# The experts' beginning laid into the first attention's last steps, and gates with tokens as rows

## The chip, the cores and the metric

The kernel runs on one core of a Trainium2 chip. The metric is the device time of one execution in microseconds, the median of several runs. TensorE's granted clock is given as a share of full speed: 1.00 is 2.4 GHz, 0.50 is 1.2 GHz.

## The reference

Two transformer layers over x of 16 sequences, 128 tokens of 128 numbers each, all in float32: cross-attention to a context, a mixture of experts, a second cross-attention (causal), and a feed-forward with quantised weights and activations. Each takes a layer norm of x and adds its result to x. What matters here is the second step:

```
t = xn * rsqrt(mean(xn * xn) + eps) * norm_weight        # xn: layer norm of x
tokens = t.reshape(2048, 128)
gate_logits = tokens @ gate_w.T                          # 8 experts
gate_scores, expert_idx = top_k(gate_logits, 2)
routing_weights = softmax(gate_scores)
combine[token, expert] += routing_weights
for each expert: acc += combine[:, e] * (gelu(tokens @ W1.T + B1) @ W2.T + B2)
return xn + acc
```

All eight experts are computed for every token, and their outputs are weighted by `combine`, which is zero for six of them. The second attention's keys and values come from the same context as the first's and do not depend on the experts.

## The kernel before

Every engine has its own program, in order, and the engines meet at semaphores. Five parts follow one another: `context` (projections for the first attention), `attention` of layer 0, `experts`, `attention` of layer 1, `ternary_ffn`. B = 16 sequences are the tiles of 128 tokens; they form NG = 4 groups of G = 4 (GT = 512 tokens). There are E = 8 experts with two halves (M = 2) of hidden size 128 each.

**Attention** is a pipeline over steps b. In one step TensorE takes up to four sequences at different depths: scores of b+2, shifted scores of b, the product with the values of b-1 (line 1052), the projection of b-2. In the last steps, B-1, B and B+1, there are no new scores, and TensorE waits for a chain: ScalarE copies the sums (`copy_sums`, line 1268), TensorE turns them back (`turn_back`, line 1077), VectorE normalises (lines 1196, 1198), TensorE turns the output (`turn_output`, line 1083), ScalarE copies it (`copy_output`, line 1280), TensorE projects (`project`, line 1087), VectorE adds to x (`residual`, line 1203).

**Work of the next part between the steps.** `experts` gives each engine's program as a generator. From step B-2 on, attention calls `next(beside)` at the end of each step, four times (after B-2, B-1, B and B+1), and the generator runs to its next `yield`. Before the change TensorE's and ScalarE's generators of `experts` yield four times with nothing between, so all their work comes after the attention. VectorE's and GpSimd's also start after it.

**The experts' tokens.** GpSimd (groups 0 to 2, `normalise_group`, lines 377 and 380) and VectorE (group 3, line 365) write normalised tokens `tk`. TensorE turns four tiles of a group (`turn_tokens`, line 1619), ScalarE copies them to `tok_t`, scaled by the norm's weight (`copy_tokens`, line 1756). `tok_t` then has the model's numbers as partitions and tokens as columns. The PSUM banks that `experts` uses were the attention's: the two for turned tokens (`ps_q`, `ps_c`) and those for the hidden layer (`ps_h`) belong to the scores, `ps_ym` to the shifted scores, `ps_g` to the sums and turned maxima, `ps_b` to the output. Its waits at the start are for these.

**The gate before** (line 1627) is one product per group with `gate_w` as weights (8 columns) and 512 tokens moving; the result stands with experts as partitions, in `ps_ym`. ScalarE copies it (line 1763) and TensorE turns 16 tiles of 8x128 (`turn_logits`, line 1634) to have tokens as partitions. VectorE then takes the two best per token in a chain of small instructions (from line 1496), ScalarE gives one Exp (line 1787), and `comb` is the weights. `c_g` (line 1541) is the copy of a group's weights.

**The experts' products** of a group: `hidden(g, e)` is two products with 512 columns (line 1642), `activate` the two Gelu (line 1771), `out(g, e)` eight products with the hidden tile as weights (line 1652), and VectorE adds four tiles to x, each scaled by its column of `c_g` (line 1552). `hidden(g, e + 1)` stands ahead of `out(g, e)`. In the first group TensorE also computes the second attention's keys and values (`context_group`, lines 1607 and 1610), which ScalarE copies away (`copy_context`); `turn_weights` turns `c_g` for `bias`. `h_ready`, `y_read`, `k_copied` and `v_ready` keep PSUM and SBUF tiles from being overwritten early. ScalarE's functions need their table loaded: Exp and Gelu are in different tables, and a load stands ahead of the first instruction that needs one.

Before the change the order on TensorE is: turns 0 and 1, hidden(0, 0), gates 0 and 1, turns 2 and 3, gates 2 and 3, turn_logits, hidden(0, 1), context 0, out(0, 0), and so on, with contexts 1 to 3 after out(0, 3) to out(0, 5).

Of the kernel before, what the change touches and what calls it, by code (L numbers as in the profile page):

```python
# [1389 lines left out]
def experts(nc, t, c):  # L1390
# [6 lines left out]
    with ExitStack() as ph:  # L1397
# [3 lines left out]
        def sem(name):  # L1401
            return ph.enter_context(nc.semaphore(name))
# [15 lines left out]
        lg_t = c["probs"][0:E, 0]  # L1418
# [9 lines left out]
        x_added, rank_ready, lg_done, lg_ready = sem("x_added"), sem("rank_ready"), sem("lg_done"), sem("lg_ready")  # L1428
# [49 lines left out]
        def on_vector(dve, ahead):  # L1478
# [15 lines left out]
            dve.wait_ge(g_done, 1)  # L1494
# [106 lines left out]
        def on_tensor(pe, ahead):  # L1601
            for b in range(B - 2, B + 2):
                yield
# [18 lines left out]
            def gate(g):  # L1622

                pe.wait_ge(tok_ready, g + 1)

                wait(pe, lg_ready, g - 1)
                pe.matmul(ps_y[0:E, g % 2, :], gate_w[:], tok_t[:, g * GT:(g + 1) * GT], start=True, stop=True)\  # L1627
                  .then_inc(lg_done, 1)

            def turn_logits(g):  # L1630
                pe.wait_ge(lg_ready, g + 1)
                for j in range(G):
                    b = g * G + j
                    last = pe.transpose(ps_g[:, b * E:(b + 1) * E], lg_t[:, g, j * P:(j + 1) * P], ident[0:E, 0:E])
                return last
# [36 lines left out]

            pe.wait_ge(c["max_done"][0], 2 * B)
            pe.wait_ge(c["exp_done"][0], NQ * B)
            pe.wait_ge(c["ot_ready"][0], B)
            pe.wait_ge(c["x_ready"][0], B)
            pe.wait_ge(c["gate_in"], 16 * 4)
            turn_tokens(0)
            turn_tokens(1)
            pe.wait_ge(tok_ready, 1)  # L1680
            pe.wait_ge(c["expert_in"][0], 16 * 4)
            hidden(0, 0)
            gate(0)
            gate(1)
            turn_tokens(2)
            turn_tokens(3)
            gate(2)
            gate(3)
            for g in range(NG):
                last = turn_logits(g)  # L1690
            last.then_inc(g_done, 1)

            def group(g, first=False):
                if not first:
                    hidden(g, 0)
                for e in range(E):
                    if first and e + 1 == 2:
                        pe.wait_ge(c["expert_in"][1], 16 * 2 * (E - 2))
                    if e + 1 < E:
                        hidden(g, e + 1)  # L1700
                    if first and e == 0:
                        context_group(0)
                    if first and e == 5:

                        pe.wait_ge(wsum_ready, 3)
                        pe.wait_ge(b_read, 1)
                        pe.matmul(ps_b[:, 0:3], c["ones"][:], wsum[:], start=True, stop=True).then_inc(sums_done, 1)
                    if e == 2:
                        if first:

                            pe.wait_ge(v_ready, 1)
                        turn_weights(g)
                    if e == 3:
                        bias(g)
                    if isinstance(g, int) and g == NG - 1 and E - 3 <= e:
                        next(ahead)
                    out(g, e)
                    if first and 3 <= e < 3 + NG - 1:
                        if e == 3:

                            pe.wait_ge(ct_ready, 1)

                        pe.wait_ge(k_copied, 2 * (e - 2))
                        pe.wait_ge(v_ready, e - 2)
                        context_group(e - 2)
                    if not first:
                        if e == 3:

                            queries.turn(pe, g - 1, ps_c[:])
                        if e == 4:  # L1730
                            queries.project(pe, g - 1, ps_q[:])
# [10 lines left out]
        def on_scalar(act):  # L1742
            for b in range(B - 2, B + 2):
                yield
# [14 lines left out]
            act.wait_ge(c["pv_done"][0], (B - 1) * NQ)  # L1759

            def copy_logits(g):
                act.wait_ge(lg_done, g + 1)
                act.activation(lg_t[:, g], ps_y[0:E, g % 2, :], ACT.Copy).then_inc(lg_ready, 1)

# [8 lines left out]

            act.wait_ge(c["gate_in"], 16 * 4)
            copy_tokens(0)
            copy_tokens(1)
            activate(0, 0)
            copy_logits(0)
            copy_logits(1)
            copy_tokens(2)  # L1780
            copy_tokens(3)
            copy_logits(2)
            copy_logits(3)
            activate(0, 1)
# [4 lines left out]
            def group(g, first=False):  # L1789
                for e in range(E):  # L1790
                    if not (first and e < 2):
                        activate(g, e)
                    if e == 2:
                        act.wait_ge(ct_done, g + 1)
                        wait(act, b_done, g)
                        act.activation(c_t[:], ps_c[0:E, :], ACT.Copy).then_inc(ct_ready, 1)
                    if first and 4 <= e < 4 + NG - 1:
                        copy_context(e - 3)
# [346 lines left out]
```

## Time and profile before

| | |
|---|---|
| median of 3 runs | 388.64 us |
| the runs | 388.64, 388.12, 391.62 us |
| the profiled execution: its time | 392.01 us |
| its span, first to last instruction | 390.3 us |
| mean granted clock | 0.924 |
| TensorE matmuls busy | 328.7 us (84%) |
| VectorE busy | 264.0 us (68%) |
| ScalarE busy | 218.1 us (56%) |
| GpSimd busy | 129.6 us (33%) |

The profile page's times of instructions are those of the one profiled execution, from the start of its span; the time of an execution has 1.7 us more around the span. Matmuls are pipelined: the busy time of one is longer than the distance to the next. PE stands for TensorE's matmuls, PEld for its loads of weights, DVE for VectorE, ACT for ScalarE, POOL for GpSimd, SP for SyncE, which issues transfers.

### The profile page before, as it was taken

What the parts mean: (1) busy time and instruction counts of PE and PEld (TensorE: products, weight loads), DVE (VectorE), ACT (ScalarE), POOL (GpSimd) and SP (SyncE); (2) the same over time, 40 slices, a digit from 0 to 9 for tenths busy, and PEclk for the clock granted to TensorE, in tenths of its full rate; (3) what the DMA queues carried; (4) which work ended last, traced back from release to release, by engine and by line L of the source; (5) the groups of instructions that cost most, each with busy time, mean ns of one, the idle gap of its engine ahead of it and who ended that gap; (6) DMA issues with size and microseconds to landing.
All of it is one profiled execution on the core that took longest, in us unless ns stands there. A gap on an engine that the chain in (4) does not pass through costs nothing.

```text
span 390.3 us, 9359 instructions
## 1 busy us (share of the span) xinstructions
PE 328.7 (84%) x3286; PEld 242.5 (62%) x3290; DVE 264.0 (68%) x725; ACT 218.1 (56%) x441; POOL 129.6 (33%) x211
## 2 busy tenths in 40 slices
PE   2676699999979999999999999986988887737754
PEld 0353578887753677767767767765777676524533
DVE  6666768989846553574444353496799999568894
ACT  2234247777846736334344433443877677946884
POOL 7425443143641102110110101107576576512332
PEclk9969579999997999999999999996999999966797
DMA  6657885545078801560153020024344440000011
GB/s 184 175 131 188 197 216 157 162 140 171 9 207 137 169 5 31 115 126 2 39 158 92 0 41 2 0 43 125 118 147 149 127 146 8 3 0 8 23 39 41
DMA packets 60284, 37.39 MB, mean 96 GB/s; under 512 B 46780, under 2 KB 54740, under 8 KB 60244
## 3 DMA queue, kind: packets, MB, share of 16 engines
q1 hardware_dynamic: 51732, 34.15, 33.6%
q10 hardware_dynamic: 8512, 2.71, 2.9%
q8 instruction: 25, 0.41, 0.5%
q14 instruction: 15, 0.12, 0.1%
HBM read 24.60 MB, written 9.44 MB: 87 GB/s over the span
## 4 chain that ended last, share of the span: by engine, by line
PE 60%; DVE 22%; ACT 5%; DMA 4%; issue 4%; SPq 3%; ACTq 1%; DVEq 0%
PE ps_ym L1652 15%; PE ps_h L1642 15%; DVE negs L1178 8%; PE ps_vn L1052 5%; PE ps_s L1016 4%; PE ps_e L1034 4%; DMA x_all<-in_x 3%; PE ps_oy L1087 2%; DVE gu L1908 2%; DVE negs L1186 1%; PE ps_oy L1077 1%; SPq L195 1%; DMA q_rows<-neg_t 1%; PE ps_b L1669 1%; PE ps_ym L1627 1%
## 5 line engine op out<-in xcount | busy, mean ns | idle before, releaser
L1178 DVE TENSOR_REDUCE negs<-ps_s 128x8 f32<-128x1024 f32 x64 | 77.7, 1219 | 12.1 <-PE ps_s L1016 11.5
L1263 ACT ACTIVATE probs<-ps_e 128x512 f32<-128x512 f32 x128 | 69.7, 595 | 12.1 <-PE ps_e L1034 10.7
L1552 DVE SCALAR_TENSOR_TENSOR x_all<-ps_ym,c_g,x_all 128x128 f32<-128x128 f32 (+1 forms) x128 | 36.0, 345 | 58.4 <-PE ps_ym L1652 54.8
L1652 PEld LDWEIGHTS ps_ym<-w,hid 128*128 128x128 f32 x512 | 60.7, 192 | 8.2 <-issue 6.5
L1771 ACT ACTIVATE hid<-ps_h,b 128x512 f32<-128x512 f32 x64 | 43.2, 684 | 36.5 <-PE ps_h L1642 35.0
L1642 PE MATMUL ps_h<-tok_t,w 128*128 128x512 f32 (+1 forms) x128 | 62.5, 612 | 0.0
L1652 PE MATMUL ps_ym<-w,hid 128*128 128x128 f32 x512 | 62.5, 276 | 0.0
L1034 PE MATMUL ps_e<-q_rows,k_rows 76*128 76x128 bf16 x512 | 44.7, 227 | 1.2 <-DMA q_rows<-neg_t 0.5
L1016 PE MATMUL ps_s<-k_rows,q_rows 72*128 72x128 bf16 (+1 forms) x512 | 42.8, 232 | 3.3 <-DVE rest L763 1.9
L1034 PEld LDWEIGHTS ps_e<-q_rows,k_rows 76*128 76x128 bf16 x512 | 35.7, 102 | 6.1 <-issue 2.0
L1016 PEld LDWEIGHTS ps_s<-k_rows,q_rows 72*128 72x128 bf16 (+1 forms) x512 | 34.3, 104 | 6.8 <-issue 5.2
L1345 POOL TENSOR_SCALAR_AFFINE_SELECT probs<-probs 128x512 f32<-128x512 f32 x48 | 29.8, 637 | 19.6 <-ACT probs L1263 18.4
L1052 PE MATMUL ps_vn<-probs,v_aug 128*32 128x128 f32 x1024 | 36.3, 285 | 0.0
L1642 PEld LDWEIGHTS ps_h<-tok_t,w 128*128 128x128 f32 x128 | 22.6, 195 | 20.2 <-issue 14.9
L1052 PEld LDWEIGHTS ps_vn<-probs,v_aug 128*32 128x32 f32 x1024 | 27.1, 113 | 4.4 <-issue 0.7
L1337 POOL TENSOR_TENSOR v_aug<-v_all,zero 128x128 f32<-128x128 f32 x32 | 14.6, 457 | 35.8 <-PE ps_vn L1052 35.5
L1268 ACT ACTIVATE o_t<-ps_vn 128x256 f32<-128x256 f32 x32 | 12.3, 384 | 18.3 <-PE ps_vn L1052 18.3
L257 POOL TENSOR_TENSOR q_rstd<-q_vareps,half 128x4 f32<-128x4 f32 x4 | 4.0, 1010 | 52.0 <-DVE q_vareps L130 52.0
L2047 PE MATMUL ps_tf<-ident,gr 128*128 128x128 f32 x64 | 11.8, 314 | 11.0 <-ACT gr L1986 11.0
L1062 PE MATMUL ps_vn<-identb,negs 128*128 128x128 bf16 x31 | 7.2, 234 | 15.2 <-DVE negs L1189 13.6
L1275 ACT ACTIVATE neg_t<-ps_vn 48x128 bf16<-48x128 bf16 x31 | 8.2, 266 | 20.3 <-PE ps_vn L1062 20.1
L298 POOL TENSOR_TENSOR q_rest<-q_full,parts 128x512 f32<-128x512 f32 x4 | 4.6, 1158 | 44.8 <-ACT q_full L293 44.8
(222 smaller groups left out, 543.5 us busy)
## 6 DMA issues: line engine op xcount, KB each, us to landing
k_rows<-k_dram SPq DMA_DIRECT2D x32, 288.0 KB
q_rows<-q_dram SPq DMA_DIRECT2D x32, 288.0 KB
k_dram<-parts SPq DMA_DIRECT2D x35, 128.0 KB, 2.7
q_dram<-parts SPq DMA_DIRECT2D x18, 128.0 KB, 2.2
w<-in_w SPq DMA_DIRECT2D x16, 128.0 KB, 2.7
ctx_t<-in_ctx_t SPq DMA_DIRECT2D x4, 256.0 KB, 6.8
out<-x_all SPq DMA_DIRECT2D x16, 64.0 KB, 1.5
x_all<-in_x ACTq DMA_DIRECT2D x1, 768.0 KB, 11.8
```

The costliest lines, as they stand in the source:

```text
L1016: last_mm = pe.matmul(ps_s[q // 2][:, q % 2, j * P:(j + 1) * P], q_rows[0:n_rows, r, h, :], k_rows[0:n_rows, r, h, :], start=True, stop=Tr ...
L1034: last_mm = pe.matmul(ps_e[:, q % 2, j * P:(j + 1) * P], k_rows[0:ROW_CAUSAL, r, h, :], q_rows[0:ROW_CAUSAL, r, h, :], start=not masked, s ...
L1052: last_mm = pe.matmul(ps_v[VW * j:VW * (j + 1), (q // 2) * P:(q // 2 + 1) * P], pair[:, (q % 2) * VW:(q % 2 + 1) * VW], probs[:, s, q, j * ...
L1178: dve.tensor_reduce(negs[:, b % 2, pair * PAIR:(pair + 1) * PAIR], ps_s[pair][:].rearrange("p n (h k) -> p (n h) k", h=HQ), AX_X, ALU.max, ...
L1263: act.activation(probs[:, s, q, :], ps_e[:, q % 2, :], ACT.Exp, scale=SCALE).then_inc(exp_done, 1)
L1268: act.activation(o_t[:, b % 2, :], ps_v, ACT.Copy).then_inc(ot_ready, 1)
L1337: pool.tensor_tensor(v_aug[:, b % 2, :, 0:4:3, 0:DK], c["v"][:, layer, b, :].rearrange("p (g n d) -> p g n d", n=2, d=DK), c["zero"][:].re ...
L1345: pool.affine_select(out=probs[:, b % 2, q, :], in_=probs[:, b % 2, q, :], compare_op=ALU.is_ge, fill=0.0, base=0, pattern=[[0, HQ], [1, P ...
L1552: dve.scalar_tensor_tensor(out=batch_of(x_all, g * G + j), in0=ps_y[:, e % 2, j * D:(j + 1) * D], scalar=c_g[:, j, e:e + 1], in1=batch_of( ...
L1642: pe.matmul(ps_h[:, m, :], w1[:, e, m * P:(m + 1) * P], tok_t[:, bass.ds(g * GT, GT)], start=True, stop=True).then_inc(h_done, 1)
L1652: last = pe.matmul(ps_y[:, e % 2, j * D:(j + 1) * D], hid[:, (e % 2) * M + m, j * P:(j + 1) * P], w2[:, e, m, :], start=(m == 0), stop=(m ...
L1771: act.activation(hid[:, (e % 2) * M + m, :], ps_h[:, m, :], ACT.Gelu, bias=b1[:, e * M + m:e * M + m + 1]).then_inc(h_ready, 1)
```

## The change

TensorE's and ScalarE's generators of `experts` yield between their first pieces: turns of group 0 come after step B-1, turns of group 1 after step B, hidden(0, 0) after step B+1, each with ScalarE's copy after the same step. After step B+1 ScalarE also runs one Gelu on a single column. The gate takes the turned tokens as weights, a tile at a time, and `gate_w` as the moving side: four products of 8 columns per group, which give tokens as partitions in `ps_g` directly; the copies of logits and `turn_logits` go. The order on TensorE becomes: turns 0, turns 1, hidden(0, 0), gates 0 and 1, turns 2, hidden(0, 1), gate 2, turns 3, out(0, 0), gate 3, context 0, hidden(0, 2), out(0, 1), context 1, hidden(0, 3), turn_weights, and contexts 2 and 3 come after out(0, 3) and out(0, 4). ScalarE copies contexts at other places to match.

```diff
-        lg_t = c["probs"][0:E, 0]
+        warm_gelu = sb("warm_gelu", [P, 1], F32)
...
-            dve.wait_ge(g_done, 1)
+            dve.wait_ge(g_done, NG)
...
         def on_tensor(pe, ahead):
-            for b in range(B - 2, B + 2):
-                yield
...
             def gate(g):
                 pe.wait_ge(tok_ready, g + 1)
-                wait(pe, lg_ready, g - 1)
-                pe.matmul(ps_y[0:E, g % 2, :], gate_w[:], tok_t[:, g * GT:(g + 1) * GT], start=True, stop=True)\
-                  .then_inc(lg_done, 1)
-
-            def turn_logits(g):
-                pe.wait_ge(lg_ready, g + 1)
-                for j in range(G):
-                    b = g * G + j
-                    last = pe.transpose(ps_g[:, b * E:(b + 1) * E], lg_t[:, g, j * P:(j + 1) * P], ident[0:E, 0:E])
-                return last
+                for b in range(g * G, (g + 1) * G):
+                    last = pe.matmul(ps_g[:, b * E:(b + 1) * E], tok_t[:, b * P:(b + 1) * P], gate_w[:],
+                                     start=True, stop=True, skip_group_check=True)
+                last.then_inc(g_done, 1)
...
+            yield
             pe.wait_ge(c["max_done"][0], 2 * B)
-            pe.wait_ge(c["exp_done"][0], NQ * B)
-            pe.wait_ge(c["ot_ready"][0], B)
-            pe.wait_ge(c["x_ready"][0], B)
-            pe.wait_ge(c["gate_in"], 16 * 4)
             turn_tokens(0)
+            yield
             turn_tokens(1)
+            yield
             pe.wait_ge(tok_ready, 1)
             pe.wait_ge(c["expert_in"][0], 16 * 4)
             hidden(0, 0)
+            yield
+            pe.wait_ge(c["exp_done"][0], NQ * B)
+            pe.wait_ge(c["ot_ready"][0], B)
+            pe.wait_ge(c["gate_in"], 16 * 4)
             gate(0)
             gate(1)
             turn_tokens(2)
+            hidden(0, 1)
+            pe.wait_ge(c["x_ready"][0], B)
+            gate(2)
             turn_tokens(3)
-            gate(2)
+            out(0, 0)
             gate(3)
-            for g in range(NG):
-                last = turn_logits(g)
-            last.then_inc(g_done, 1)
...
-                    if e + 1 < E:
+                    if e + 1 < E and not (first and e == 0):
                         hidden(g, e + 1)
...
-                            pe.wait_ge(v_ready, 1)
+                            pe.wait_ge(v_ready, 2)
                         turn_weights(g)
...
-                    out(g, e)
-                    if first and 3 <= e < 3 + NG - 1:
+                    if not (first and e == 0):
+                        out(g, e)
+                    if first and e in (1, 3, 4):
+                        n = (1, 3, 4).index(e) + 1
...
-                        pe.wait_ge(k_copied, 2 * (e - 2))
-                        pe.wait_ge(v_ready, e - 2)
-                        context_group(e - 2)
+                        pe.wait_ge(k_copied, 2 * n)
+                        pe.wait_ge(v_ready, n)
+                        context_group(n)
...
         def on_scalar(act):
-            for b in range(B - 2, B + 2):
-                yield
...
+            yield
             act.wait_ge(c["gate_in"], 16 * 4)
             copy_tokens(0)
+            yield
             copy_tokens(1)
+            yield
+            act.activation(warm_gelu[:], c["ones"][:, 0:1], ACT.Gelu)
+            yield
             activate(0, 0)
-            copy_logits(0)
-            copy_logits(1)
             copy_tokens(2)
+            activate(0, 1)
             copy_tokens(3)
-            copy_logits(2)
-            copy_logits(3)
-            activate(0, 1)
             copy_context(0)
...
+                    if first and e == 2:
+                        copy_context(1)
...
-                    if first and 4 <= e < 4 + NG - 1:
-                        copy_context(e - 3)
+                    if first and e in (4, 5):
+                        copy_context(e - 2)
```

## Rows read from the trace of the kernel before

**Rows 1.** Stretches: us, busy (instructions) of PE, PEld, DVE, ACT, POOL, clock, DMA, GB/s.
```profile
112.40:115.80 3.40, 1.73 (x11) 0.93 (x7) 1.25 (x5) 0.66 (x2) 2.15 (x4) 1.00 0.82 256
116.30:122.30 6.00, 5.96 (x13) 2.85 (x14) 4.02 (x22) 3.54 (x5) 1.65 (x1) 0.50 0.81 161
128.50:257.60 129.10, 129.08 (x755) 92.55 (x755) 65.12 (x222) 59.04 (x92) 11.71 (x11) 1.00 0.26 60
378.70:382.00 3.30, 1.88 (x17) 1.32 (x15) 3.12 (x9) 2.55 (x5) 1.48 (x3) 1.00 0.09 25
```

**Rows 2.** The chain of waits at the experts' beginning: start, us, engine, tile, line.
```profile
116.33 1.09 PE ps_q L1619 x4
118.28 3.78 PE ps_h L1642 x4
122.06 2.15 PE ps_ym L1627 x4
125.56 1.88 PE ps_ym L1627 x4
127.44 1.09 PE ps_g L1634 x16
```

**Rows 3.** The chain of waits in the experts' first group, at full clock.
```profile
130.44 0.86 PE ps_q L1607 x2
...
132.19 1.79 PE ps_ym L1652 x16
133.98 1.72 PE ps_h L1642 x4
```

**Rows 4.** TensorE in order of time: start, us, line, instruction, [idle before <- releaser].
```profile
114.46 0.33 PE L1083 MATMUL ps_oy<-ident,o 128*128 128x128 f32 x1 [0.68 <-DVE o L1198]
...
124.12 0.66 PE L1619 MATMUL ps_q<-ident,tok_tk 128*128 128x128 f32 x4
...
154.77 0.28 PE L1707 MATMUL ps_b<-wsum,ones 128*128 128x3 f32 x2
154.91 2.03 PE L1652 MATMUL ps_ym<-w,hid 128*128 128x128 f32 x16
```

**Rows 5.** ScalarE in order of time.
```profile
114.82 0.28 ACT L1280 ACTIVATE oo_t<-ps_oy 128x128 f32<-128x128 f32 x1 [1.89 <-PE ps_oy L1083]
117.54 0.69 ACT L1756 ACTIVATE tok_t<-ps_q,norm_w 128x512 f32<-128x512 f32 x1 [2.44 <-PE ps_q L1619]
...
119.02 1.28 ACT L1771 ACT_TABLE_LOAD   x1
...
132.93 1.28 ACT L1787 ACT_TABLE_LOAD   x1
134.23 0.22 ACT L1787 ACTIVATE ex<-diff 128x16 f32<-128x16 f32 x1
```

**Rows 6.** GpSimd, then VectorE, in order of time.
```profile
113.37 1.04 POOL L380 TENSOR_TENSOR tok_tk<-tok_tk,rstd 128x512 f32<-128x512 f32 x1
...
119.37 1.12 DVE L365 TENSOR_SCALAR tok_tk<-x_all,mean,rstd 128x128 f32<-128x128 f32 x4 [1.77 <-POOL rstd L358]
...
120.68 4.20 DVE L1489 TENSOR_SCALAR x_all<-x_all,tok_x_scl,tok_x_off 128x128 f32<-128x128 f32 x16
128.57 0.29 DVE L1496 COPY logits<-ps_g 128x128 f32<-128x128 f32 x1 [3.69 <-PE ps_g L1634]
...
132.46 0.18 DVE L1516 TENSOR_TENSOR diff<-best 128x16 f32<-128x16 f32 x1
136.03 0.18 DVE L1541 COPY c_g<-comb 128x32 f32<-128x32 f32 x1
```

**Rows 7.** SyncE's issues in order of time, then an issue's size and median time to landing.
```profile
107.17 0.82 SPq L1002 DMA_DIRECT2D b<-in_b  x2
...
109.39 0.43 SPq L156 DMA_DIRECT2D w<-in_w  x1
...
w<-in_w SPq DMA_DIRECT2D x16, 128.0 KB, 2.7
```

More of the change, by code:

```diff
@@ L1427, in experts @@
         ps_b = ph.enter_context(nc.psum_tensor("ps_b", [P, GT], F32))
-        x_added, rank_ready, lg_done, lg_ready = sem("x_added"), sem("rank_ready"), sem("lg_done"), sem("lg_ready")
+        x_added, rank_ready = sem("x_added"), sem("rank_ready")
         k_done, k_copied, k_rest_ready, k_split, k_stored, v_done, v_ready = (
@@ L1757, in copy_tokens @@
                    .then_inc(tok_ready, 1)
[L1759 to L1763, printed above, removed]
             def activate(g, e):
```

## The prediction

> **What bounds the kernel now.** I read the stretches first, then the chain of waits between the first attention and the end of the experts, then each engine's order of instructions around that seam. From 128.5 us to 257.6 us TensorE is never idle: 129.08 of 129.10 us [rows 1]. Whatever starts that stretch earlier, or takes TensorE work out of it, moves the end of the kernel one for one, as long as no other engine comes in late. The change is all in front of that stretch and in its first 10 us.
>
> In front of it TensorE loses time in three ways. It waits in the attention's last steps: two stops of 0.68 us for VectorE's normalised output (at 111.14 and 114.46, one shown) [rows 4], and after 112.4 us it is busy for 1.73 of 3.4 us [rows 1]. From 116.3 to 122.3 us it is busy almost all the time, but at a granted clock of 0.50, that is 1.2 GHz, not 2.4 [rows 1]; it fell after the idle steps and rose after some 6 us of work. And it does work that the change drops: 16 turns of the gate's logits, 1.09 us [rows 2]. In the chain TensorE's pieces follow one another, but for the stretch from 124.21 to 125.56 [rows 2]: it is ScalarE's, whose copies stand in a row ahead of the third gate.
>
> **The start.** Four turns of group 0 go behind turn_back of step B-1, four of group 1 behind that of step B. Four turns take 0.66 us at 2.4 GHz from the first start to the last end, so each group fits into a stop of 0.68 us [rows 4]. What else is queued: on ScalarE the two copies of 0.69 us now stand ahead of copy_output(B-2) and copy_output(B-1). The second of these was ready at 114.82 [rows 5]. Turns issued at 113.6 end at about 114.2, so the copy runs to 114.9 and copy_output is some 0.1 us late. VectorE's residual of the last batch and its chain of variance, root and normalise are late by as much, which is covered: their product, the tokens of group 3, is ready at 120.5 [rows 6] and is turned at about 122 us in the new order. The first copy has a wait of its own, for gate_in, and copy_output(B-2) is queued behind it: the last of those four loads is issued by 108.0, and with the 2.7 us that an expert's weights of 128 KB take to land it is in by 110.7, just before the copy's turn (exponentials end at about 110.9). At worst it is as late as the fourth load of weights, issued at 109.39 and in by 112.1, and the attention's tail is 1 us longer; a gain is excluded. I take it as met, since these loads are far smaller [rows 7]. By 112.1 the first expert's weights are in too. So hidden(0, 0) begins when the last projection is issued, at about 115.5, not at 118.28 [rows 2]: **2.8 us**. Group 2's tokens are there at 114.4 (GpSimd's second step, 113.37 + 1.04) [rows 6]. The queues of SP and GpSimd keep their order.
>
> **hidden(0, 0).** It took 3.71 us at 1.2 GHz (118.28 to 121.99, where the gate's weights go in); at 2.4 GHz the same four instructions take 1.72 [rows 2, 3]. If the clock holds, **2.0 us**.
>
> **The gates.** Old: a matmul of two passes with 512 columns per instruction, 1.88 us for two gates at 2.4 GHz [rows 2], 2.13 us for the first two. New: eight instructions per gate, 128x128 weights and 8 columns. The trace has no such shape. The nearest in columns is the product for the weights' sums, 128x128 weights and 3 columns: two instructions, and the next product begins 0.14 us later, 0.07 each, but its first weights were loaded beforehand [rows 4]. The other bound is out(): 16 instructions with the same weights and 128 columns, 1.79 us or 0.112 each [rows 3]. I take 0.111, as each pass needs its own weights: 0.89 us a gate. Below, 0.56 would give another 1.3 us over four gates. So the first pair is cheaper by 2.13 - 1.78 = **0.35 us** (the clock again), the second by **0.03 us**: at equal clock the gates win nothing.
>
> **Turns of groups 2 and 3, and the logits.** From 124.12 to 125.56 TensorE gave 1.44 us to eight turns and the wait for ScalarE; at out()'s pace of 0.11 a turn they take 0.88 us, with hidden(0, 1) and out(0, 0) between a turn and its gate: **0.56 us**. Four copies of logits leave ScalarE. turn_logits, **1.09 us**, is gone [rows 2]. The table load for Gelu (1.28 us, 119.02) moves to ScalarE's idle time at 115.2 [rows 5]: worth nothing by itself, but without it activate(0, 0) would be late for hidden(0, 1).
>
> **After the gates.** The same products in another order. Stepping through at 2.4 GHz: gates 0 and 1 end at 119.0, turns 119.4, hidden(0, 1) 121.2, gate 2 122.0, turns 122.5, out(0, 0) 124.3, gate 3 125.2. VectorE, busy with x until 124.88 [rows 6], starts at about 125.4, not 128.57, and diff is done 4.07 us later, at 129.5 (128.57 to 132.64) [rows 6]. TensorE meanwhile has context 0, hidden(0, 2), out(0, 1), context 1: 1.75 (130.44 to 132.19) + 1.72 + 1.79 + 1.75 = 7.0 us, to 132.2 [rows 3]. Context 1 waits for the copies of context 0, done at about 127.7, and gate 2 for the last residual, done at 116: both long met. ScalarE: ex at 129.5, Gelu's table again until 131.0, activate(0, 2) until 132.3 (hidden(0, 3) needs its first half, 131.7), copy_context(1) until 133.9. turn_weights now waits for v_ready 2, that copy's end, and TensorE arrives at 133.9: cover of about 0.1 us, the thinnest of all. VectorE's c_g is there at 131.5, as now 1.98 us after ex begins [rows 5, 6]. So I cost the added wait at nothing; if ScalarE is a microsecond late, that microsecond is lost.
>
> That rests on the Exp table being loaded ahead of the wait for diff, as Gelu's was at 119.02, 0.74 us into a product of which the first half alone takes 1.9 [rows 2, 5]; if it waits, ex is 1.28 us later and the two stalls at hidden(0, 3) and turn_weights come to 1.2 us. A switch cost 1.28 us, and the ACTIVATE began 0.02 us after (132.93 + 1.28, then 134.23) [rows 5].
>
> The Trainium skill ("ScalarE: Activation LUTs", section What ACT_TABLE_LOAD costs) counts about 2.66 us for every switch, a drain of 1.38 behind the load. By that figure the two switches around ex would take an estimated 2.4 us out of the gain and the sum would be 4.4. The trace disagrees, with its 0.02 us behind the load.
>
> **Sum.** 2.8 + 2.0 + 0.35 + 0.56 + 0.03 + 1.09 = 6.8 us against the profiled execution: 392.0 - 6.8 = 385.2. That execution stands 3.4 us above the median of the runs, 388.64, and one run, 391.62, stands where it does. The stretch at 1.2 GHz cost about 3.0 us of these terms (2.0 at hidden, 0.35 at the gates, some 0.65 at the first turns). The simplest reading is that the two lower runs did not have it. Then they gain only 6.8 - 3.0 = 3.8, and 388.64 - 3.8 = **384.8**, the forecast. Both ways meet within 0.4.
>
> **Rivals.**
> *The clock falls all the same.* Between 112.5 and 115.4 TensorE still only turns, projects and waits; the four added turns of group 1 and the start of hidden(0, 0) are all that is new. For it: this stretch was 1.73 of 3.4 us busy, and then the clock fell [rows 1]. Against it: 378.7 to 382.0, with 1.88 of 3.3 us, held 1.00 [rows 1]. Then, as now, more than 6 us from about 116 run at half and some 3.3 are lost: 388.1, no change. The Trainium skill ("TensorE: Matmul & The Clock Gate", Part 4, PE-mode transpose) says that turns do not count as busy for the clock as matmuls do, and by that rule this rival's 388.1 would be the time. The stretch at 378.7, eight turns of sixteen matmuls at a granted 1.00, speaks against it.
> *The clock stays low through the whole beginning* (the other side). Before, the products with 512 columns ran until the clock rose [rows 1, 2]. Now gates of 8 columns and turns follow hidden(0, 0) at once. If it stayed at 1.2 GHz until gate 3, the 9.7 us of work from 115.5 to 125.2 would take 19.4: 384.8 + 9.7 = 394.5, slower. It decides against the change once the low stretch costs more than 3.8 us, that is, lasts longer than 7.6 us. Against it: the full products hidden(0, 1) and out(0, 0) stand in between.
> *ScalarE's order stalls TensorE.* The 1.2 us above, at hidden(0, 3) and turn_weights: 386.0.
> *The median had the slow stretch too,* and the profiled execution was longer for another reason: 388.64 - 6.8 = 381.8. For it: the rows of one execution do not say which runs had it.
>
> **Chances.** Forecast 0.47, clock falls 0.20, median had it 0.20, ScalarE 0.07, clock stays low 0.06. The forecast's own range is 383.3 to 386.2: 1.3 us less with cheap gates, 1 us of thin covers more, and a little for the start. The range to 8 in 10 takes in the 381.8 and the 388.1: 381.4 to 388.3. A measurement of this kernel tells about 1% from no change, that is 384.75 and below. The forecast lies on that line, so a little over half of it (0.26) counts as faster, with the 0.20 of the slow median and a few hundredths from a clock that falls for less: faster 0.49, same 0.45, slower 0.06.
>
> **What would show each step.** The start: turns of groups 0 and 1 at about 110.3 and 113.6 and hidden(0, 0) at 115.5. The clock: 1.00 from 116 to 123; if it is 0.50 there, one of the two clock rivals holds, and how long it lasts tells which. The gates: eight instructions in 0.89 us. ScalarE: the Exp load right behind copy_context(0), and no idle time of TensorE ahead of turn_weights. The sum: hidden(1, 0), the second group's first product, begins 6.8 us earlier. I am wrong if TensorE is idle between 116 us and that product for more than 1 us together, if the attention's last residual is later than 116.2, or if the stretch from hidden(1, 0) to the end is not as long as before.

## The result and the profile after

The changed kernel takes 385.69 us, the median of six runs (382.69 to 386.18); six runs of the kernel before, the three known at the prediction among them, have a median of 390.3 us (388.12 to 392.79). The ratio of the runs is 0.9874, 95% interval 0.9836 to 0.9913: faster by 1.3% (the two medians alone give 0.9882). A run more than 1.5% above the fastest of its kernel is left out of a ratio, here and below. The forecast was 384.8 us in a range of 381.4 to 388.3. The profiled execution took 386.15 us with a span of 384.4, against 392.0 and 390.3 before.

The same execution in stretches (us, then busy time and instructions of PE, PEld, DVE, ACT, POOL, then the granted clock, the share and rate of DMA):

```profile
110.00:115.00 5.00, 3.67 (x48) 2.52 (x48) 1.88 (x7) 2.90 (x8) 4.25 (x6) 1.00 0.79 256
115.00:125.00 10.00, 9.99 (x67) 8.08 (x68) 7.18 (x33) 5.50 (x8) 1.65 (x1) 1.00 0.82 162
125.00:157.00 32.00, 31.95 (x191) 23.44 (x191) 18.68 (x59) 17.45 (x28) 4.70 (x4) 1.00 0.45 89
256.50:266.70 10.20, 7.70 (x77) 6.08 (x78) 6.63 (x12) 4.01 (x9) 7.19 (x11) 0.50 0.44 121
```

Where the kernel before ran at 0.50 [rows 1], the granted clock is now 1.00, and TensorE is busy for 41.94 of the 42 us from 115 us to hidden(1, 0) (the ends of matmuls are modelled, so a stop of 0.31 us, found below, doesn't show in that sum). Another stretch at 0.50, at the second attention's beginning, is 10.2 us long; it was 6.8 us in the profiled execution of before.

TensorE across the seam (start, us, line, instruction, tiles and shapes, count, idle time before and its releaser); it answers to [rows 2] and [rows 4]:

```profile
110.14 0.60 PE L1617 MATMUL ps_q<-ident,tok_tk 128*128 128x128 f32 x4
...
113.46 0.60 PE L1617 MATMUL ps_c<-ident,tok_tk 128*128 128x128 f32 x4
114.30 0.33 PE L1083 MATMUL ps_oy<-ident,o 128*128 128x128 f32 x1 [0.24 <-DVE o L1198]
115.01 0.49 PE L1087 MATMUL ps_oy<-attn_w,oo_t 128*128 128x128 f32 x2 [0.38 <-ACT oo_t L1280]
115.33 1.88 PE L1633 MATMUL ps_h<-tok_t,w 128*128 128x512 f32 x4
117.05 1.85 PE L1624 MATMUL ps_g<-gate_w,tok_t 128*128 128x8 f32 x16
118.75 0.64 PE L1617 MATMUL ps_q<-ident,tok_tk 128*128 128x128 f32 x4
119.22 1.88 PE L1633 MATMUL ps_h<-tok_t,w 128*128 128x512 f32 x4
120.94 0.95 PE L1624 MATMUL ps_g<-gate_w,tok_t 128*128 128x8 f32 x8
121.75 0.63 PE L1617 MATMUL ps_c<-ident,tok_tk 128*128 128x128 f32 x4
122.22 1.95 PE L1643 MATMUL ps_ym<-w,hid 128*128 128x128 f32 x16
124.01 0.96 PE L1624 MATMUL ps_g<-gate_w,tok_t 128*128 128x8 f32 x8
...
131.92 1.98 PE L1633 MATMUL ps_h<-tok_t,w 128*128 128x512 f32 x4
133.95 0.60 PE L1652 MATMUL ps_c<-ident,c_g 128*8 128x128 f32 x4
...
156.99 3.87 PE L1633 MATMUL ps_h<-tok_t,w 128*128 x8
```

The same of the kernel before, with the starts from which its terms are counted below:

```profile
115.15 0.49 PE L1087 MATMUL ps_oy<-attn_w,oo_t 128*128 128x128 f32 x2 [0.37 <-ACT oo_t L1280]
...
121.99 2.20 PE L1627 MATMUL ps_ym<-tok_t,gate_w 128*8 128x512 f32 x4
...
125.56 1.88 PE L1627 MATMUL ps_ym<-tok_t,gate_w 128*8 128x512 f32 x4 [0.34 <-ACT tok_t L1756]
127.38 1.16 PE L1634 MATMUL ps_g<-ident,probs 8*128 8x8 f32 x16
128.46 1.98 PE L1642 MATMUL ps_h<-tok_t,w 128*128 128x512 f32 x4
...
163.82 3.87 PE L1642 MATMUL ps_h<-tok_t,w 128*128 x8
```

The turns sit in the attention's stops, which shrink from 0.68 to 0.24 us (the second stop is shown). hidden(0, 0) starts 0.32 us after the last projection. Two gates take 1.70 us (117.05 to 118.75), a single one 0.81. Only hidden(0, 3) and turn_weights behind it show a loss: from the start of the one to that of the other it is 2.03 us, where the same product at full clock takes 1.72 [rows 3]. The chain of waits leads to the cause (start, us, engine, tile, line):

```profile
125.01 0.30 DVE logits L1496
...
127.59 0.85 DVE eq L1502
...
129.88 1.28 ACT L1759
131.18 1.26 ACT hid L1759 x2
...
133.41 0.50 ACT v_all L1745
133.95 0.60 PE ps_c L1652 x4
```

From 125.0 to 133.95 us the chain no longer runs on TensorE but through VectorE's chain of the gates, Gelu's table and ScalarE's copies. The cover ahead of turn_weights is used up, and TensorE waits 0.31 us.

One instruction of VectorE's chain, the second comparison `eq`, stands out: 0.84 us, where the same comparison took 0.29 in the kernel before. It overlaps a step of GpSimd on the copied context (`q_full`) and ends 0.14 us after it; first before, then GpSimd's step in the changed kernel:

```profile
131.16 0.29 DVE L1502 TENSOR_TENSOR eq<-second,best 128x128 f32<-128x128 f32 x1
```

```profile
127.13 1.16 POOL L1471 TENSOR_TENSOR q_full<-in_xh,parts 128x512 f32<-128x512 f32 x1 [7.95 <-ACT in_xh L1743]
```

In the kernel before that step begins at 132.50 us, behind the start of `diff` (132.46). In every trace with the new order this comparison takes 0.83 to 0.84 us, and in e2 below, where `q_full` falls on the chain's last comparison, that one takes 1.04. In the traces of before and of e3 `q_full` comes behind the chain, and both take 0.29. No run moves `q_full` alone, so that it is the cause rests on this pattern. Without the 0.55 us, ScalarE's chain would by these rows be ready 0.24 us ahead of TensorE (an estimate, 0.55 - 0.31), and nothing would be lost.

ScalarE around that place:

```profile
114.68 0.27 ACT L1280 ACTIVATE oo_t<-ps_oy 128x128 f32<-128x128 f32 x1
114.97 1.28 ACT L1768 ACT_TABLE_LOAD   x1
116.26 0.20 ACT L1768 ACTIVATE warm_gelu<-ones 128x1 f32<-128x1 f32 x1
...
127.56 1.28 ACT L1776 ACT_TABLE_LOAD   x1
129.65 0.22 ACT L1776 ACTIVATE ex<-diff 128x16 f32<-128x16 f32 x1 [0.81 <-DVE diff L1516]
129.88 1.28 ACT L1759 ACT_TABLE_LOAD   x1
131.18 1.26 ACT L1759 ACTIVATE hid<-ps_h,b 128x512 f32<-128x512 f32 x2
```

The Exp load stands right behind copy_context(0) and is done 0.81 us before `ex` begins, which waits for diff; the two Gelu begin 0.01 and 0.02 us behind the loads ahead of them. VectorE's last residual is done at 115.8 us, well ahead of the 116.2 that the prediction gave as a sign of being wrong. Its diff is done at 129.61, near the predicted 129.5, but by two errors: the chain began 0.4 us earlier than stepped through (125.01, not 125.4) and took 4.60 us, not 4.07.

```profile
115.53 0.29 DVE L1203 TENSOR_TENSOR x_all<-ps_oy,x_all 128x128 f32<-128x128 f32 x1 [1.28 <-PE ps_oy L1087]
...
129.44 0.17 DVE L1516 TENSOR_TENSOR diff<-best 128x16 f32<-128x16 f32 x1
```

**The seam alone.** From the last projection to hidden(1, 0), the second group's first product, the profiled executions took 163.82 - 115.15 = 48.67 us before and 156.99 - 115.01 = 41.98 after: 6.69 us. The times differ by 5.86 us. To separate the seam from what lies around it, each trace is cut at two points: the start of VectorE's 31st row of maxima in the first attention, ahead of which only f2 changes anything, and hidden(1, 0). The three stretches of a row add up to the span, some 1.7 us less than the time.

| kernel, profiled execution | its time | to 31st maxima | to hidden(1, 0) | to the end |
|---|---|---|---|---|
| before | 392.0 | 100.50 | 63.32 | 226.5 |
| before, second trace (b2) | 388.98 | 98.68 | 62.41 | 226.2 |
| before, third trace (b3) | 391.12 | 99.47 | 63.34 | 226.6 |
| after | 386.15 | 100.34 | 56.65 | 227.5 |
| after, second trace (after_again) | 381.53 | 97.49 | 56.63 | 225.7 |
| e1, no early start | 386.16 | 98.14 | 59.37 | 226.9 |
| e2, early start, old gates | 386.46 | 99.92 | 58.89 | 225.9 |
| e3, filler in the kernel before | 386.34 | 96.63 | 60.91 | 227.1 |
| e3, second trace | 388.18 | 98.34 | 60.91 | 227.2 |
| e4, no warm Gelu | 384.63 | 99.73 | 56.64 | 226.5 |
| e5, ScalarE late | 386.43 | 99.99 | 57.67 | 227.0 |
| f1, filler in the last part | 382.64 | 100.12 | 56.64 | 224.2 |
| f2, filler in the first attention | 387.35 | 100.78 | 56.65 | 228.2 |

The middle stretch repeats to 0.02 us wherever the code of the seam and its clock are the same. The first one spreads over 4 us.

### The profile page after: what moved, and what is told of

It reads as the page before. It is cut to its first block, busy times and chain, and to the rows that moved or that the text cites. A ratio compares the mean times of both kernels' runs of the same rounds, so it can differ in the third digit from the quotient of the medians.

```text
span 384.4 us, 9375 instructions
## 1 busy us (share of the span) xinstructions
PE 326.1 (85%) x3298; PEld 246.0 (64%) x3298; DVE 263.8 (69%) x725; ACT 215.7 (56%) x438; POOL 129.5 (34%) x211
## 4 chain that ended last, share of the span: by engine, by line
PE 61%; DVE 25%; ACT 5%; issue 4%; DMA 3%; ACTq 1%; DVEq 0%
PE ps_ym L1643 15%; PE ps_h L1633 14%; DVE negs L1178 9%; PE ps_s L1016 6%; PE ps_vn L1052 6%; PE ps_e L1034 5%; DMA x_all<-in_x 3%; PE ps_oy L1087 2%; PE ps_oy L1077 2%; DVE gu L1899 2%; DVE negs L1186 2%; PE ps_tf L2038 1%; DVE negs L1189 1%; PE ps_b L1660 1%; PE ps_vn L1062 1%
## 5 line engine op out<-in xcount | busy, mean ns | idle before, releaser
L1633 PE MATMUL ps_h<-tok_t,w 128*128 128x512 f32 (+1 forms) x128 | 60.6, 596 | 0.0
L1034 PE MATMUL ps_e<-q_rows,k_rows 76*128 76x128 bf16 x512 | 45.9, 230 | 0.8 <-ACT probs L1263 0.4
L1034 PEld LDWEIGHTS ps_e<-q_rows,k_rows 76*128 76x128 bf16 x512 | 36.6, 103 | 5.6 <-issue 2.2
L1052 PE MATMUL ps_vn<-probs,v_aug 128*32 128x128 f32 x1024 | 37.1, 289 | 0.0
L2038 PE MATMUL ps_tf<-ident,gr 128*128 128x128 f32 x64 | 12.6, 331 | 10.7 <-ACT gr L1977 10.7
```

The costliest lines, as they stand in the source:

```text
L1034: last_mm = pe.matmul(ps_e[:, q % 2, j * P:(j + 1) * P], k_rows[0:ROW_CAUSAL, r, h, :], q_rows[0:ROW_CAUSAL, r, h, :], start=not masked, s ...
L1052: last_mm = pe.matmul(ps_v[VW * j:VW * (j + 1), (q // 2) * P:(q // 2 + 1) * P], pair[:, (q % 2) * VW:(q % 2 + 1) * VW], probs[:, s, q, j * ...
L1633: pe.matmul(ps_h[:, m, :], w1[:, e, m * P:(m + 1) * P], tok_t[:, bass.ds(g * GT, GT)], start=True, stop=True).then_inc(h_done, 1)
L2038: last = pe.transpose(ps_t[:, s, k * P:(k + 1) * P], gr[:, s, k * P:(k + 1) * P], ident[:])
```

## The experiments

My theory: the change works through the clock (2.0 of hidden(0, 0) and what the gates and turns lose at half speed) and through work that begins earlier, as summed. Rivals: the new gates and order do it alone; or the clock is a by-product that other work gives back.

**e1: no early start.** The yields go ahead of everything, so that the new gates and order begin behind the attention.

```diff
-            yield
+            for b in range(B - 2, B + 2):
+                yield
...
             turn_tokens(0)
-            yield
             turn_tokens(1)
-            yield
...
             hidden(0, 0)
-            yield
...
```

> The changed kernel with its early pieces put back behind the attention: turns 0 and 1 and hidden(0, 0) come after step B+1, gates and order stay new. Sum of parts: turns begin at about 115.7, hidden(0, 0) waits for ScalarE's copy and begins at about 117.2 (118.28 before, 115.3 in the changed kernel); TensorE is as idle in the last steps as before, so the granted clock is 0.50 from about 116 for some 6.8 us. What is left of the gain is 1.1 (start) + 1.09 (no turns of logits) + 0.56 (no stop for ScalarE), about 2.8 us: hidden(1, 0) at about 161.0, a ratio of 0.993. Rival, the clock stays low longer since gates of 8 columns follow: hidden(1, 0) at 163 or later, ratio 0.998 or more. Rival, order and gates alone make the gain: hidden(1, 0) at about 157, ratio 0.987.

Measured: 386.18 us median of 4 (385.01 to 386.47), ratio to the kernel before 0.9881 (0.9852 to 0.9910). The seam takes 59.37 us: 3.95 of before's 63.32 are gone, 2.72 fewer than with the early start. The expected remainder was smaller because I took the slow stretch to be as long as before. It is there, but 3.4 us long instead of 6.8 (columns as above):

```profile
113.40:116.80 3.40, 3.40 (x10) 1.98 (x9) 1.63 (x11) 2.69 (x4) 1.48 (x1) 0.50 0.85 201
```

So without the early start the clock falls at this place, with it not. Why the stretch is shorter than in the first trace of before isn't shown by this run; b2 below has 3.4 us with the old code. The timed runs can't tell e1 from the changed kernel (0.9881 against 0.9874 and, below, 0.9843): that the early start is worth 2.7 us rests on the traces of the seam.

**e2: early start, old gates and order.** The kernel before with the early turns, copies, hidden(0, 0) and warm Gelu.

```diff
+            yield
             pe.wait_ge(c["max_done"][0], 2 * B)
...
             turn_tokens(0)
+            yield
             turn_tokens(1)
+            yield
...
             hidden(0, 0)
+            yield
...
```

> The kernel before with only the early pieces: turns 0 and 1 and hidden(0, 0) in the attention's steps, with the Gelu on one column; gates, copies and turns of logits and the order stay old. Sum of parts: the clock holds at 1.00, hidden(0, 0) begins at about 115.3, and turns of logits (1.09) and the stop for ScalarE's copies (0.56) stay: hidden(1, 0) at about 158.7, 5.1 us earlier than before, a ratio of 0.987 where the clock had fallen in the runs before. Rival, the new order is what counts: hidden(1, 0) later than 160.5, ratio 0.992 or more.

Measured: 387.6 us median of 6 (386.44 to 388.77), ratio 0.9935 (0.9909 to 0.9962). The seam takes 58.89 us: 4.43 gone where the expected was 5.1; the new gates and order give the other 2.24. The clock stays high without them:

```profile
113.00:125.00 12.00, 10.61 (x49) 4.65 (x48) 8.36 (x38) 7.82 (x13) 2.77 (x4) 1.00 0.81 164
```

Most of the shortfall of 0.7 us is one line in the timeline of TensorE. Turns 3 now come before their tokens, which VectorE makes no earlier than it did:

```profile
119.96 0.66 PE L1617 MATMUL ps_c<-ident,tok_tk 128*128 128x128 f32 x4 [0.78 <-DVE tok_tk L365]
```

With it the eight turns take 2.02 us up to the next gate (118.53 to 120.55), 0.58 more than before. The new order has hidden(0, 1) and gate 2 in front of that turn, and there it doesn't wait. The timed gain, 1.5 to 3.6 us by its interval, is less than the seam's 4.43; the one trace, 386.46 us and thus among the lowest of the six runs, doesn't show where the rest went.

**e3: the clock alone.** The kernel before, with turns and a product that nothing reads in the attention's last steps and ahead of the first real work.

```diff
+            def fill_turns():
+                for j in range(G):
+                    pe.transpose(ps_q[:, j * P:(j + 1) * P], tk[:, j, :], ident[:])
+
+            def fill_product():
+                pe.matmul(ps_h[:, 1, :], attn_w[:, 1, 1, :], ctx_t[:, 0:GT], start=True, stop=True)
...
+            fill_turns()
+            yield
+            fill_turns()
+            yield
+            fill_product()
+            yield
...
```

> The kernel before with filler on TensorE that nothing reads: four turns in each of the two stops of the attention's last steps, a product of 512 columns behind the last projection and one behind the turns of group 1; nothing is moved. If the clock is worth 3.0 us by itself and activity in the stops holds it: 1.00 from 116 to 123, hidden(0, 0) takes 1.72 us, and hidden(1, 0) is 2.6 us earlier than the 163.8 of before (3.0 less 0.4 that the filler delays), ratio 0.993. If turns do not count for the clock: it falls all the same, hidden(1, 0) at 164 or later, ratio 1.001.

Measured in the traces: the clock holds,

```profile
108.00:125.00 17.00, 15.57 (x91) 7.67 (x82) 10.75 (x46) 9.46 (x15) 4.18 (x6) 1.00 0.81 177
```

and the seam takes 60.91 us, 2.41 less than 63.32, the filler's own delay included. Measured in the runs: 390.63 us median of 10 (386.34 to 391.13), ratio 1.0002 (0.9968 to 1.0035), no difference. The runs fall into two clusters: three at 386.3 to 388.7, with mean granted clocks of 0.938 to 0.947, and seven at 390.4 to 391.1, with 0.917 to 0.937. I repeated the trace to see one of the second cluster:

> The filler kernel a second time, since its profiled execution held the clock at 1.00 and began the second group 2.4 us nearer to the last projection, while its timed runs stand in two clusters, 386.3 to 388.7 and 390.4 to 391.1 us. If filler of this amount holds the clock in some executions only, a run of the upper cluster shows 0.50 after 114 us and about 49 us from the last projection to hidden(1, 0), one of the lower cluster 46.0. Rival: the clusters come from elsewhere, and it is 46.0 either way.

It came out at 388.18 us, with the same 60.91 and a clock of 1.00 from 108 to 125. No trace of a run at 390.4 or more exists, so where those seven had the clock low stays open; the seam's 2.41 us is shown in two traces and not in the timed runs.

**b2 and b3: the kernel before, traced again.** The forecast rested on the lower runs of before lacking the slow stretch.

> The kernel before, unchanged, for a second trace. The prediction read the 3.4 us between the profiled execution and the median as the slow stretch at 116 us, which the lower runs would not have. If so, an execution of about 388.5 us shows a granted clock of 1.00 from the last projection on and hidden(1, 0) some 45.5 us after that projection, and one of about 391 us the stretch at 0.50 and 48.5 us. Rival: the slow stretch is in nearly every execution, and the spread comes from the kernel's first 60 us (the four traces so far reach one and the same score of the first attention between 96.6 and 100.5 us): 48.5 us after the projection whatever the time.

> The same once more: a third trace of the kernel before. Theory and rival as in the second.

Measured: 388.98 and 391.12 us. The slow stretch stands in both, 3.4 us long in b2 (first line) and 6.8 in b3:

```profile
116.00:119.40 3.40, 3.40 (x4) 1.18 (x4) 1.81 (x9) 2.50 (x3) 1.52 (x1) 0.50 0.80 136
```

```profile
113.00:116.00 3.00, 1.52 (x7) 1.17 (x8) 1.55 (x11) 0.28 (x1) 0.65 (x3) 0.81 0.82 248
116.00:119.40 3.40, 3.40 (x9) 1.96 (x8) 1.56 (x8) 2.70 (x4) 1.65 (x1) 0.50 0.83 158
119.40:122.00 2.60, 2.60 (x4) 0.25 (x4) 2.56 (x13) 1.33 (x2) 0.00 (x0) 0.56 0.77 131
```

b2 lies 3.0 us below the first trace; its shorter stretch is worth 0.91 of that (63.32 - 62.41), the start-up 1.82, and the rest lies after the seam. This low run of before is thus mostly one with a quick start.

**e4: no warm Gelu.** The one-element Gelu is left out.

```diff
-            act.activation(warm_gelu[:], c["ones"][:, 0:1], ACT.Gelu)
```

> The changed kernel without the Gelu on one column. As the prediction put it, the table load would then make activate(0, 0) late for hidden(0, 1): its first Gelu at about 117.5 and TensorE idle for 0 to 1 us ahead of hidden(0, 1). Rival, from the load that goes ahead of the wait of its own activation: the load stands at 115.0 as with the extra Gelu, the first Gelu at about 116.3, and no time changes (0.1 us).

Measured: 384.63 us in one run, the seam 56.64 against 56.65. ScalarE's timeline shows the load at the same place, behind copy_output:

```profile
114.07 0.27 ACT L1280 ACTIVATE oo_t<-ps_oy 128x128 f32<-128x128 f32 x1
114.36 1.28 ACT L1759 ACT_TABLE_LOAD   x1
115.78 0.69 ACT L1759 ACTIVATE hid<-ps_h,b 128x512 f32<-128x512 f32 x1
```

The load stands ahead of its activation's wait by itself (hidden(0, 0), which that Gelu reads, only begins at 114.72), so the warm instruction changes nothing.

**e5: ScalarE late.** Two copies that nothing reads, 1.1 us together, ahead of copy_context(1).

```diff
                     if first and e == 2:
+                        for _ in range(2):
+                            act.activation(c["probs"][:, 0, _, :], ctx_t[:, 0:GT], ACT.Copy)
                         copy_context(1)
```

> The changed kernel with two copies of 512 columns (1.1 us) added to ScalarE ahead of copy_context(1); nothing reads them. If the cover ahead of turn_weights is as thin as stepped through (0.1 us), TensorE is idle there for about 1.0 us more and hidden(1, 0) comes 1.0 us later after the last projection than the changed kernel's 41.77 us: 42.8. Rival: there is slack that the trace does not show, or it is made up later in the group: 41.8 to 42.1.

Measured: the seam takes 57.67 us, 1.02 more than 56.65, and TensorE shows it in one place:

```profile
131.56 1.99 PE L1633 MATMUL ps_h<-tok_t,w 128*128 128x512 f32 x4
134.63 0.60 PE L1652 MATMUL ps_c<-ident,c_g 128*8 128x128 f32 x4 [1.09 <-ACT v_all L1745]
```

Nearly all of the copies' 1.1 us is lost, as the prediction said of this wait.

**after_again: the changed kernel, timed and traced again.**

> The changed kernel itself, timed beside the one with filler, and for another trace. From the traces so far: 41.8 us from the last projection to hidden(1, 0), clock 1.00 in it; a ratio to the kernel before between 0.984 (every execution before has the slow stretch, 6.7 us gained and some given back at the end) and 0.990 (none has it, 3.8 us).

Measured: 384.15 us median of 6 (380.16 to 386.3), the kernel before beside it 389.6 of 11 (388.06 to 394.36), ratio 0.9843 (0.9788 to 0.9898). The traced run took 381.53 us with the same seam, 56.63.

**f1 and f2: fillers elsewhere.** If a held clock pays at the seam, it should pay where other stretches run at 0.50. f1 adds bf16 products in the last part of the kernel; f2 adds products to the first attention's beginning.

```diff
+            def fill(bank, n):
+                for _ in range(n):
+                    pe.matmul(bank, xq_t[:, 0, :], c["ffn_wq"][:, 0, :], start=True, stop=True)
...
+            fill(ps_d[:, 1, :], 9)
             turn_x(1)
...
```

> The changed kernel with filler on TensorE in the feed-forward's first steps: 24 products of 512 columns in bfloat16 (0.22 us each at 2.4 GHz) that nothing reads, put where TensorE waited 2.6, 2.2, 1.1 and 1.1 us between 336 and 352 us. In the changed kernel the granted clock is 0.50 there for 17 of 20 us. If the filler holds it, TensorE's pieces in the chain (turns of 1.1 us instead of 0.65, gate and up of 0.63 instead of 0.38) shorten and the time from the first product with the gates to the end falls from 50.3 to 51.0 us to about 49; total about 384.5, a ratio of 0.984. Rival: VectorE and ScalarE set the pace there (VectorE over 0.9 busy in most of it), and the filler changes nothing or adds 0.5 us.

Measured: 384.14 us median of 6 (382.64 to 386.0), ratio 0.9869 (0.9832 to 0.9906). In the trace the stretch after hidden(1, 0) is 224.2 us, where the traces of the changed kernel have 225.7 to 227.5; the median is that of the changed kernel beside it (384.15). The traced run is the lowest of the six, so the shorter last stretch is shown in one trace and no gain in the timed runs.

```diff
+            def fill(n):
+                for _ in range(n):
+                    pe.matmul(ps_oy[:, 0:256], attn_w[:, 0, 1, :], c["ctx_t"][:, 0:256], start=True, stop=True)
...
+                if layer == 0 and b in (0, 1):
+                    fill((5, 2)[b])
                 if exists(b + 1) and b >= 0:
                     turn_maxima(b + 1)
...
```

> The changed kernel with products that nothing reads on TensorE in the first attention's beginning (256 columns of the key weights by the context, 4 of them ahead of the first scores, 2 ahead of scores(1,0), 1 ahead of turn_maxima(0), 5 ahead of turn_maxima(1), 2 ahead of turn_maxima(2)), where TensorE idled 1.87, 1.03, 0.52, 1.83 and 0.89 us in the trace of the changed kernel and the granted clock was 0.50 for 13.7 to 20.5 us from 37 on in its traces. Theory A (the length of that slow stretch is where the runs' spread arises): the clock stays at 1.00 from 34 to 58, VectorE's 31st row of maxima of the first attention, seen between 96.6 and 100.5 in the traces so far, stands at 94 to 96.5, and the time is 380 to 382 with a smaller spread. Rival B (VectorE's maxima and the transfers, at a share of 0.9 there, set the pace): the clock holds but the 31st maxima stay at 96.5 or later, and the time is that of the changed kernel, 384 to 386. Rival C: the clock falls all the same, and the products cost up to 1 us.

Measured: 388.09 us median of 12 (386.31 to 391.3), ratio 0.9964 (0.9931 to 0.9997), so slower than the changed kernel, whose interval ends at 0.9913. The clock held until 49.8 us, where the changed kernel ran at 0.50 from 38 to 58; first f2, then after:

```profile
38.00:50.00 12.00, 9.70 (x109) 7.53 (x111) 8.87 (x14) 3.95 (x9) 5.06 (x19) 0.99 0.91 209
```

```profile
38.00:58.00 20.00, 16.74 (x175) 14.22 (x175) 13.18 (x21) 7.04 (x16) 9.63 (x19) 0.50 0.90 217
```

In that time TensorE still waits for the transfers of the queries' rows; that a faster TensorE can't bring these sooner is argued, not shown (f2, TensorE in order of time):

```profile
47.47 0.62 PE L1016 MATMUL ps_s<-k_rows,q_rows 72*128 72x128 bf16 x8 [0.80 <-DMA q_rows<-q_dram]
48.45 0.62 PE L1034 MATMUL ps_e<-q_rows,k_rows 76*128 76x128 bf16 x8 [0.36 <-DMA q_rows<-neg_t]
```

The 31st maxima stand at 100.78 us, later than in every other trace, as rival B of that expectation had it. By this trace theory A, that this slow stretch makes the runs' spread, falls. Rival B's time, 384 to 386 us, was missed too: why f2's median is above that of the changed kernel is not settled.

## Why the prediction was right, and where it was wrong

**The seam, term by term.** From the two TensorE timelines, predicted and measured:

| term | predicted | measured | from |
|---|---|---|---|
| start of hidden(0, 0) | 2.8 | 2.81 | (118.28 - 115.15) - (115.33 - 115.01) |
| hidden(0, 0) at full clock | 2.0 | 1.99 | 3.71 - 1.72 |
| gates 0 and 1 | 0.35 | 0.43 | 2.13 - 1.70 |
| turns 2 and 3, ScalarE's stop | 0.56 | 0.50 | 1.44 - 0.94 |
| gates 2 and 3 | 0.03 | 0.20 | 1.82 - 1.62 |
| turns of the logits | 1.09 | 1.08 | 128.46 - 127.38 |
| stall at turn_weights | 0 | -0.31 | 1.72 - 2.03 |
| sum | 6.8 | 6.70 | |

The gates cost 0.81 to 0.85 us, not 0.89: 0.101 to 0.106 us for an instruction with 128x128 weights and 8 columns, nearer to the 0.112 of 128 columns [rows 3] than to the 0.07 of preloaded weights [rows 4]. The wait of turn_weights, costed at nothing with a cover of 0.1 us, costs 0.31: TensorE was there at 133.64 us (131.92 + 1.72), 0.26 sooner than stepped through, and ScalarE only at 133.95, since VectorE's chain, which began 0.4 sooner, took 4.60 us instead of 4.07, with the one comparison of 0.84. e5 shows that a further delay there is paid almost in full. The sum comes out because these two misses cancel.

**The step that failed** is the base: "The simplest reading is that the two lower runs did not have it", which cut the gain from 6.8 to 3.8 and set it against 388.64. The 3.4 us between profiled time and median were read as the slow stretch. But that stretch stands in all three traces of before, at 388.98 us too, 3.4 to 6.8 us long, and the traces differ most before the seam: the 31st maxima lie at 98.68 to 100.50 us in these three traces and at 96.63 to 100.78 in all thirteen. Whether the untraced runs at 388.12 and 388.64 had the stretch can't be told. The three runs shown were also low: 43 later runs of before have a median of 390.0 us. So the mechanism at the seam was right, but it is partly luck that 384.8 came out near the measured time; two errors met: a base 1.7 us below the median of the six runs of before, and a gain taken at 3.8 where the medians of the first set differ by 4.6.

**Between the 6.7 us and the timed gain.** Three traces on either side (before, b2, b3; after, after_again, e4, which runs the same seam) differ by 6.2 us on average from the 31st maxima to the end: means of 289.4 and 283.2. Of the seam's mean gain of 6.4 us (63.02 to 56.64), 0.2 is lost after it. In the first pair of traces it was 1.0 (227.5 against 226.5), with 10.2 us at a clock of 0.50 near 256 us instead of 6.8; in the second trace of the changed kernel, 225.7, it was none. The prediction's condition that the stretch from hidden(1, 0) on be as long as before thus failed in the first pair, by what also differs between traces of one kernel. The two timed gains are 1.3% (0.9 to 1.6) and 1.6% (1.0 to 2.1); 6.2 us would be 1.6%, inside both intervals. It doesn't hold for every kernel here that the timed gain is the seam's: for e2 and e3 it is 1.9 and 2.5 us less, and that stays open.

**The rivals.** *The clock falls all the same* did not happen: 1.00 from 115 to 125 us. By the rule that the Trainium skill gives ("TensorE: Matmul & The Clock Gate", Part 4, PE-mode transpose), turns would not have kept the clock. Here turns came together with projections and, from 115.33 on, hidden(0, 0), so no run separates their share. e1 shows that without the early work the clock falls, e2 and e3 that early turns with a product behind them hold it. *The clock stays low throughout* did not happen either. *ScalarE's order stalls TensorE* named hidden(0, 3) and turn_weights with 1.2 us together; only the second stalls, by 0.31, and the rival's cause, an Exp load that waits, did not occur. *The median had the slow stretch too* was nearest in its mechanism: the traces show the stretch at a low time too, and all terms of the sum. Its 381.8 is 3.9 us too low: 1.7 of them because it subtracted from the low 388.64, the rest because the medians of the first set differ by 4.6 us and not 6.8.

**Smaller claims.** copy_output(B-1) was not late by 0.1: oo_t begins 0.38 us behind the start of its turn (114.30 to 114.68), as before (0.36) [rows 4, 5]. That "without it activate(0, 0) would be late for hidden(0, 1)" was wrong, as e4 shows; the prediction had itself seen a load go ahead of its wait. For a table switch the Trainium skill ("ScalarE: Activation LUTs", What ACT_TABLE_LOAD costs) gives about 2.66 us. Here the load takes 1.28 us and the next Gelu begins 0.01 to 0.02 us later, as ScalarE's rows above show.

## What to carry to other kernels

Cost a seam at the clock that the trace grants it, and ask which work could be put into the idle steps ahead of it: here 4.4 of 6.7 us came from pieces moved early, with 2.0 of them the same four matmuls at full clock. Before a single profiled execution is compared with a median, cut several traces at a point that no edit touches; a spread that stands before the change says nothing about the change. A moved wait costed at nothing deserves an experiment that delays its releaser by a microsecond: it shows at once whether the cover is real.

## What the runs showed of the hardware

- Executions of one kernel differ in how long the clock is low, at the same places: 3.4 to 6.8 us at the seam of before, 13.7 to 20.5 us near 38 us in the traces of the changed kernel. Over the 43 later runs of before the mean granted clock lies between 0.920 and 0.938, and a run's time tends to fall as it rises (correlation of the two: -0.67).
- A higher mean clock by itself was no gain: f2's runs have mean clocks of 0.934 to 0.956 and take 386.31 to 391.3 us; the changed kernel has 0.918 to 0.944 and takes 380.16 to 386.3.
- A table load stands ahead of its activation's wait with no instruction to call it early (e4: 114.36, activation at 115.78).
- A VectorE comparison of two tiles of 128x128 took 0.83 to 1.04 us instead of 0.29 in each of the eight traces in which it overlapped GpSimd's `q_full`, and ended 0.14 to 0.15 us after that step (127.13 + 1.16 against 127.59 + 0.84). In the five traces without this overlap it took 0.29.
